# A fused attention and mixture-of-experts block: the last three experts computed for both token groups in one product, and the second group's tokens turned and routed earlier

**Profiler page.** How to read it: one execution, slowest core, us unless ns; L and a number is a source line. 1 busy time by engine, 2 the same in 40 slices (tenths; PEclk the granted TensorE clock), 3 DMA queues, 4 the chain that set the end, 5 groups by cost and what they waited for, 6 DMA issues and landing times.

```text
span 144.7 us, 4475 instructions; the slowest of 8 cores (144.1 to 144.7 us)
## 1 busy us (share of the span) xinstructions
PE 130.6 (90%) x1832; PEld 95.4 (66%) x1832; DVE 117.3 (81%) x232; ACT 97.3 (67%) x185; POOL 31.6 (22%) x47
## 2 busy tenths in 40 slices
PE   7978999898999889998889988899999999999970
PEld 4422666555556555564655555688899999999960
DVE  5069989999999999999999999755476876467872
ACT  3345448999997999998797989999534661313500
POOL 7923970071507260001020001120010200001000
PEclk9999999999999999999999999999999999999998
DMA  4581446733154400000000000000000000000101
GB/s 93 144 180 36 95 146 146 192 102 111 40 168 113 109 5 1 5 1 5 0 5 3 5 0 5 1 5 5 0 2 0 5 0 0 5 0 0 36 2 36
DMA packets 6211, 6.54 MB, mean 45 GB/s; under 512 B 1648, under 2 KB 4208, under 8 KB 6192
## 3 DMA queue, kind: packets, MB, share of 16 engines
q1 hardware_dynamic: 5360, 5.74, 15.1%
q10 hardware_dynamic: 832, 0.53, 1.7%
HBM read 4.20 MB, written 0.26 MB: 31 GB/s over the span
## 4 chain that ended last, share of the span: by engine, by line
PE 62%; ACT 23%; issue 6%; DVE 6%; DVEq 0%; ACTq 0%
ACT probs L785 20%; PE psO L557 12%; PE wide L535 8%; PE psO L682 7%; PE wide L640 6%; PE wide L641 5%; PE wide L642 5%; PE psO L470 4%; PE wide L508 4%; DVE maxima L902 4%; PE psM L535 3%; PE psM L682 2%; PE psO L476 1%; PE psM L476 1%; DVE KX L891 1%
## 5 line engine op out<-in xcount | busy, mean ns | idle before, releaser
L902 DVE TENSOR_REDUCE maxima<-wide 128x2 f32<-128x1024 f32 x64 | 74.2, 1207 | 1.4 <-PE wide L508 1.2
L785 ACT ACTIVATE probs<-wide 128x512 f32<-128x512 f32 x74 | 42.7, 603 | 6.1 <-PE psM L535 2.6
L557 PE MATMUL psO<-probs,VX 128*32 128x128 f32 x1024 | 39.4, 278 | 1.6 <-ACT turned_sb L799 0.4
L535 PE MATMUL wide<-QX,KX 32*128 32x256 f32 x180 | 30.9, 323 | 3.4 <-ACT probs L785 0.9
L508 PE MATMUL wide<-KX,QX 32*128 32x512 f32 x128 | 31.8, 497 | 1.4 <-DVE KX L891 1.4
L557 PEld LDWEIGHTS psO<-probs,VX 128*32 128x32 f32 x1024 | 24.8, 109 | 10.5 <-ACT probs L785 4.2
L535 PEld LDWEIGHTS wide<-QX,KX 32*128 32x128 f32 x180 | 18.6, 183 | 13.3 <-ACT probs L785 12.5
L785 ACT ACTIVATE probs<-psM 128x512 f32<-128x512 f32 x38 | 23.0, 604 | 2.7 <-PE wide L535 1.6
L865 ACT ACTIVATE silu_sb<-wide 128x512 f32<-128x512 f32 x16 | 9.6, 599 | 18.5 <-PE wide L642 18.4
L535 PE MATMUL psM<-QX,KX 32*128 32x256 f32 x76 | 18.9, 328 | 2.1 <-ACT probs L785 0.8
L640 PE MATMUL wide<-x1T_hi,w_hi 128*128 128x256 f32 x64 | 19.5, 305 | 0.0
(11 more groups left out here) (128 smaller groups left out, 133.4 us busy)
## 6 DMA issues: line engine op xcount, KB each, us to landing
w_in<-w SPq DMA_DIRECT2D x8, 256.0 KB, 3.6
w_sb<-w SPq DMA_DIRECT2D x8, 128.0 KB, 3.6
KX<-k_parts SPq DMA_DIRECT2D x3, 256.0 KB, 3.8
xT_sb<-xT SPq DMA_DIRECT2D x2, 256.0 KB, 2.8
QX<-turned_max SPq DMA_DIRECT2D x32, 1.0 KB
KX<-k_parts ACTq DMA_DIRECT2D x3, 128.0 KB, 2.7
QX<-q_parts SPq DMA_DIRECT2D x3, 128.0 KB, 2.6
xres_sb<-xres SPq DMA_DIRECT2D x1, 256.0 KB, 3.7
```

The lines of the kernel that those rows point to most:

```text
L535: last = nc.tensor.matmul(score_bank(n, head)[:, k * G:(k + 1) * G], KX[rows, at, keys], QX[rows, at, g * G:(g + 1) * G], start=True, stop ...
L557: last = nc.tensor.matmul(psO[at:at + VCOLS, pg % 2 * P:(pg % 2 + 1) * P], VX[:, j * KT + k, 2 * pair + head, :], probs[:, n % PBUF, head ...
L785: nc.scalar.activation(probs[:, n % PBUF, head * KT:(head + 1) * KT].rearrange("p h t -> p (h t)"), score_bank(n, head), ACT.Exp, scale=SC ...
L902: nc.vector.tensor_reduce(maxima[:, pg % 2, half, :, tile], wide[max_buffer("maxima", m)][:, :].rearrange("p (h k) -> p h k", h=2), AX_X, ...
```

**Timings so far.**

- median of 3 runs: 146.62 us (146.38 to 147.33)
- profiled execution: 146.93 us, span of its slowest core 144.7 us (cores 144.1 to 144.7)
- TensorE, busy share of the span: 130.6 us, 90%
- VectorE / ScalarE / GpSimd: 117.3 us, 81% / 97.3 us, 67% / 31.6 us, 22%
- TensorE busy from 105 to 140 us: 5.00 us of every 5.00 us, granted clock 1.00
- `up_times` (L1065) x16: 689 ns each
- `add_expert` (L1077), from one `down` bank: 346 ns each, two a step
- silu (L865) x16: 599 ns each
- table load of ScalarE: 1283 ns each; two of them surround the exp of the second group's router
- last matmul starts / last instructions: 139.55 us / 144.7 us

**Reference program.**

```python
def attention(x, w_qkv, w_out):            # 16 heads of 8
    q, k, v = split(x @ w_qkv)
    return merge(softmax(q @ k.T / sqrt(8)) @ v) @ w_out

def experts(x, router_w, w13, w2):         # E=8 experts, H=128, I=256, top K=2
    probs = softmax(einsum("bsh,eh->bse", x, router_w))
    weights, indices = top_k(probs, 2)
    weights = weights / (weights.sum(-1, keepdims=True) + 1e-6)
    gate, up = split(einsum("bsh,ehi->bsei", x, w13), 2)
    y = einsum("bsei,eih->bseh", silu(gate) * up, w2)
    return (take(y, indices) * weights[..., None]).sum(axis=2)

x = layernorm(x + attention(x))            # x: (4, 1024, 128)
x = layernorm(x + experts(x))
```

**Modification.** Experts 0 to 4 stay as they were for each group. For experts 5, 6 and 7, one step now computes one block of 128 hidden columns for both groups (512 token columns) in place of two blocks for one group (256 each). The 16 steps become: five of group 0, six of both groups (the first of each pair is followed by the `down` of group 0, the second by that of group 1), five of group 1. `down` trails by 2 steps, not 4. The second group's norm stands ahead of `up_times(3)`; its turning stands after `up(4)`, ahead of `down(2)`, where it stood between `gate(5)` and `up(5)`; the routing product stands in step 5, not 6; and the tokens of group 1 are first read by `gate(5)`, not `gate(8)`.

```diff
--- before.py
+++ after.py
@@ -75,7 +75,26 @@
 TAKEN = 2
 BLOCKS = NI // P
 STEPS = GROUPS * NX
-DLAG = 4
+ALONE = 5
+DOUBLES = range(ALONE, 2 * NX - ALONE)
+
+
+def step_at(f):
+
+    if f < ALONE:
+        return 0, f, None
+    if f in DOUBLES:
+        e, block = divmod(f - ALONE, BLOCKS)
+        return block, ALONE + e, block
+    return 1, f - DOUBLES.stop, None
+
+
+def slots_of(g):
+
+    return [f for f in range(STEPS) if step_at(f)[0] == g]
+
+
+DLAG = 2
 HBUF = 6
 SILUS = 4
 NORMS = 2 * GROUPS * GT
@@ -642,7 +661,11 @@
                 return nc.tensor.matmul(target, low, high_t, start=False, stop=True)
 
             def gate_or_up(f, which):
-                g, e = divmod(f, NX)
+                g, e, block = step_at(f)
+                if block is not None:
+                    cols = slice(which * NI + block * P, which * NI + (block + 1) * P)
+                    both = (x[:, :, :].rearrange("p g t -> p (g t)") for x in (x1T_hi, x1T_lo))
+                    return three_passes(psB[f % BUFFERS][:, which * BANK:(which + 1) * BANK], w13_hi[:, e, cols], w13_lo[:, e, cols], *both)
                 tokens = x1T_hi[:, g, :], x1T_lo[:, g, :]
                 for blk in range(BLOCKS):
                     cols = slice(which * NI + blk * P, which * NI + (blk + 1) * P)
@@ -651,8 +674,8 @@
                 return last
 
             def gate(f):
-                if f % NX == 0:
-                    pe.wait_ge(x1T_split, f // NX + 1)
+                if f in (0, ALONE):
+                    pe.wait_ge(x1T_split, 1 if f == 0 else 2)
                 if f == 0:
                     pe.wait_ge(w_split, NX)
                     pe.wait_ge(max_done, ENTRIES)
@@ -670,16 +693,20 @@
 
             def down(f):
 
-                e = f % NX
+                g, e, block = step_at(f)
                 if f == 0:
                     pe.wait_ge(out_copied, PGS)
-                pe.wait_ge(h_done, f + 1)
+                pe.wait_ge(h_done, f + (2 if block == 0 else 1))
                 if f == NX + 1:
                     pe.wait_ge(ranked_ready, GROUPS)
                 need(pe, y_added, (f if f <= NX else f - 1) * GT)
                 for t in range(GT):
                     for blk in range(BLOCKS):
-                        last = nc.tensor.matmul(y_bank(f, t), hT[:, f % HBUF, blk, t * P:(t + 1) * P], w2_sb[:, e, blk, :],
+                        if block is None:
+                            tokens = hT[:, f % HBUF, blk, t * P:(t + 1) * P]
+                        else:
+                            tokens = hT[:, (f - block + blk) % HBUF, g, t * P:(t + 1) * P]
+                        last = nc.tensor.matmul(y_bank(f, t), tokens, w2_sb[:, e, blk, :],
                                                 start=(blk == 0), stop=(blk == BLOCKS - 1))
                     last.then_inc(y_ready, 1)
 
@@ -734,13 +761,13 @@
                 if f == 2:
                     project_out(1)
                 if f == 5:
-                    turn_x1(1)
-                if f == 6:
                     route(1)
                 if f < STEPS:
                     up(f)
                 if f == 1:
                     turn_att(1)
+                if f == 4:
+                    turn_x1(1)
                 if f >= DLAG:
                     down(f - DLAG)
 
@@ -868,7 +895,7 @@
                 silu(f)
                 if f == 1:
                     copy_attT(1)
-                if f == 5:
+                if f == 4:
                     copy_x1T(1)
                 if f == 6:
                     router_exps(1)
@@ -1061,19 +1088,21 @@
             def up_times(f):
                 dve.wait_ge(silu_done, f + 1)
                 dve.wait_ge(up_ready, f + 1)
-                need(dve, y_ready, (f - HBUF + 1) * GT)
+                if f >= HBUF:
+                    need(dve, y_ready, (f - HBUF + (2 if step_at(f - HBUF)[2] == 0 else 1)) * GT)
                 nc.vector.tensor_tensor(hT[:, f % HBUF], psB[f % BUFFERS][:, BANK:2 * BANK].rearrange("p (b t) -> p b t", b=BLOCKS),
                                         silu_sb[:, f % SILUS], ALU.mult).then_inc(h_done, 1)
 
             def add_expert(f, t):
 
-                g, e = divmod(f, NX)
+                g, e, _ = step_at(f)
+                before = slots_of(g).index(f)
                 dve.wait_ge(y_ready, f * GT + t + 1 if f == STEPS - 1 else (f + 1) * GT)
-                if e == 0:
+                if before == 0:
                     settle()
                 else:
-                    dve.wait_ge(y_added, (f - 1) * GT + t + 1)
-                former = x1_sb if e == 0 else y_sb
+                    dve.wait_ge(y_added, slots_of(g)[before - 1] * GT + t + 1)
+                former = x1_sb if before == 0 else y_sb
                 nc.vector.scalar_tensor_tensor(out=y_sb[:, g, t, :], in0=y_bank(f, t), scalar=shares[:, g, e, t:t + 1],
                                                in1=former[:, g, t, :], op0=ALU.mult, op1=ALU.add).then_inc(y_added, 1)
 
@@ -1086,13 +1115,16 @@
 
             def statistics2(g):
                 for t in range(GT):
-                    dve.wait_ge(y_added, ((g + 1) * NX - 1) * GT + t + 1)
+                    dve.wait_ge(y_added, slots_of(g)[-1] * GT + t + 1)
                     statistics(GROUPS + g, y_sb[:, g, t, :], t)
                 moments(GROUPS + g)
                 add_eps(GROUPS + g)
 
             normalize(TURNS - 1)
             for f in range(STEPS + DLAG):
+                if f == 3:
+                    inverse_root(1)
+                    norm1(1)
                 if f < STEPS:
                     up_times(f)
                 if f == 1:
@@ -1101,20 +1133,17 @@
                         residual_statistics(1, t)
                     moments(1)
                     add_eps(1)
-                if f == 3:
-                    inverse_root(1)
-                    norm1(1)
                 if f >= DLAG:
                     for t in range(GT):
                         add_expert(f - DLAG, t)
-                if f == 6:
+                if f == 7:
                     share(1)
                 if f == 5:
                     rank_logits(1)
                     mark_taken(1)
-                if f == NX + DLAG:
+                if f == slots_of(0)[-1] + DLAG + 1:
                     statistics2(0)
-                if f == NX + DLAG + 2:
+                if f == slots_of(0)[-1] + DLAG + 3:
                     inverse_root(2)
                     norm2(0)
```

**After the run.** Slower: a run takes 0.97% more time than it did.

The changed kernel takes 148.76 us (median of 11 runs), the kernel before in the same comparison 147.33 us (11 runs). The ratio to the kernel before is 1.0097, with a 95% interval of 1.0067 to 1.0127: about 1.4 us slower (0.0097 x 147). The prediction had +0.4 us, 147.0 us against the 146.62 us of the kernel before that it started from. In this comparison the kernel before itself took 0.7 us more than those 146.62 us, so of the 1.8 us between 147.0 and 148.76 us, 0.7 us are the base and 1.0 us what the change cost beyond the forecast.

The account below looks back on a forecast made before the run. The prediction took TensorE, busy without a break through all expert steps, to bound the kernel. Its terms, -0.55 - 0.1 + 0.95 + 0.25, were summed to about +0.5 us, likeliest 147.0 us, range 145.9 to 148.1 us.

Parts of the forecast that it names:

- The wait for the second group's tokens: At gate(5), TensorE waits about 0.9 to 1.0 us for group 1's tokens, needed earlier; the norm should be ready by then.
- What the wide products save: In six double steps, 36 products of 512 columns at 0.213 to 0.224 us save 0.4 to 0.8 us, 0.55 us likeliest.
- The late adds: VectorE's adds after the two table loads and behind the first group's final norm delay down products, 0.25 us together.
- Two `down` products moved between gates: Two more down products stand between gates instead of in the closing row, worth perhaps 0.1 us.
- No extra loss at the end: The closing chain after the last product is unchanged.
- strongest way to end slower: 512 columns cost exactly two of 256; gate(5) wait and late adds reach 1.6 us: 148.2 us; slower by over 1%: 0.16.
- The shorter lag: down trailing by 2 leaves VectorE less slack; two adds each hold a down product back by 0.1 to 0.2 us.

**Why the prediction was wrong in size, and right in its largest term.**

The prediction's terms add up to +0.55 us; it called that about +0.5 us and gave 147.0 us, only 0.4 us above the 146.62 us of the kernel before. It held a change within 1% most likely. Measured were +1.4 us, a ratio of 1.0097 (1.0067 to 1.0127), and 148.76 us, above its range of 145.9 to 148.1 us. That the time lies above the range is in part the base: the kernel before took 147.33 us beside it, and 146.62 + 1.4 us would have been 148.0 us, just inside. The loss itself is 2.5 times the sum of the terms. The main cause is a wait of TensorE in front of the first product that reads both groups: the split tokens of the second group are needed three steps sooner, but their chain (turning, copy, high part, low part, 2.02 us) was moved by less than one step, and only one `down` of 0.81 us runs under it. TensorE stood still for 1.05 us there. With four double steps in place of six, so that the first of them comes one step later, this wait was gone and the kernel took 1.0012 times the time of before; with all six kept and only the turning put half a step sooner, 0.70 us of the wait went and the expert steps became 0.72 us shorter. The second cause is the `down` product of step 8, which starts 0.36 us late, because VectorE's add that frees its bank stands behind ScalarE's two table loads, and which costs 0.47 us in all; with the routing product alone put back in step 6 the kernel took 1.0065 times the time of before. With the later first double step and the routing product in step 6 together it took 0.9981 (0.9972 to 0.9990), so these two waits are the loss.

- **The wait for the second group's tokens: right.** The prediction put it at 0.9 to 1.0 us from the durations of the old chain; it measured 1.05 us, and the norm was ready in time, as forecast (109.32 us for a turning at 110.80 us).
- **What the wide products save: the step that failed most.** The prediction compared the distance of two products of 256 columns, 0.117 us, with 256 columns at 2.4 GHz, 0.107 us, and held that a product of 512 pays the difference of 0.010 us once at most (0.224 us), or not at all (0.213 us). It gave the 36 wide products 0.55 us. In the trace products of 512 columns start 0.230 us apart, at a granted clock of 1.00. The excess over the arithmetic grows with the columns, from 0.010 us at 256 to 0.017 us at 512, so two of 256 cost only 0.005 us more than one of 512: 36 x 0.005 = 0.2 us at most, and 6 x 0.02 = 0.12 us by the length of the steps (2.28 us against 2.30 us). A kernel with no double step and one with four differed by no more than 0.06 us in their expert steps. The Trainium skill, TensorE: Matmul & The Clock Gate, section Back-to-back issue gap, gives for the gap of an isolated matmul, in nanoseconds at 2.4 GHz, columns over 2.4 plus 2.5: 109 and 216 ns. The trace's 117 and 230 ns lie above both, and the trace decides; the difference between two narrow products and a wide one is 2.5 ns by the page and 5 ns in the trace, and by the page the saving would be 36 x 2.5 ns = 0.09 us, an estimate.
- **The late adds: a right place, the wrong reason, half the size.** The prediction gave 0.25 us to two late adds, one behind the two table loads and one behind the first group's final norm, and blamed the lag of 2. The one behind the table loads, in step 8, cost 0.47 us by itself. That cost does not come from the lag: with the lag still 2 and the routing product back in step 6 it vanished. At either lag, `down` in step 8 needs the add that VectorE does in step 7 behind that step's `up_times`. The add behind the first group's final norm held nothing up: from the `down` of step 10 on TensorE waits for no add. ScalarE starts its two table loads for the router's exp right behind the silu of step 6, wherever the routing product stands. From the start of that silu to the end of the add it takes 5.28 us, and the silu starts 0.20 us after the gate of step 6 is through. From the end of this gate to the `down` of step 8 TensorE took 5.76 us before (113.35 to 119.11 us) and 5.26 us after (116.42 us to 121.68 us, when it was due), less than those 5.48 us. Most of the missing 0.5 us is the routing product: in step 6 it held the next product of `up` back by 0.36 us and, with the switch to another kind of product, the one after that by 0.08 us, and so had padded exactly this stretch. The loads measured 1.28 us each; the Trainium skill, ScalarE activation tables: per-element evaluation and per-set limits, section What a function is on this engine, gives 1283 ns between functions of different sets, and the trace agrees (1283 ns).
- **Two `down` products moved between gates, 0.1 us: right.** Behind the last gate, where `down` follows `down`, one takes 0.96 us, between gates 0.89 us (0.81 us and a slower start of the next gate), so two of them bring 0.14 us.
- **No extra loss at the end: right.** On core 0 the span ends 5.0 us after the start of the last product, before and after (139.12 to 144.1 us, 140.51 to 145.5 us), and in the changed kernel, with its lag of 2, the closing products ran without a wait.
- **The sum.** Predicted -0.55 - 0.1 + 0.95 + 0.25; the traces give -0.15 - 0.14 + 1.05 + 0.47 = +1.23 us of the 1.36 us by which the expert steps grew. Of the rest, 0.08 us is the `down` of step 9, which starts its weight load late (0.89 us from its start to the next gate in place of 0.81). By its times this is a late add too: on core 0 the add of the step before ends at 124.11 us and the weight load starts at 124.22 us; no run isolates it. The remaining 0.05 us was not itemised. The prediction had named this outcome as its strongest way to end slower: nothing saved by the wide products, and the wait and the late adds at 1.6 us. They measured 1.05 + 0.47 + 0.08 = 1.60 us, against about 0.15 us saved.
- **The shorter lag: harmful in a place that the prediction did not name.** The kernel before with only the lag shortened to 2 took 1.0024 times as long (1.0008 to 1.0039), since the norm of the second group then stands ahead of an add in step 3. The change had moved the norm, and that wait did not occur in it. A single part of a change put in alone can cost what the whole does not.

**What to carry to other kernels.**

Before a size is blamed on a fixed cost per instruction, it has to be seen at two sizes: one distance alone cannot tell a cost per instruction from a rate below the nominal one. Here it was both: of the 0.010 us only about 0.005 us came once per product. Where an engine runs without a break, a consumer that is moved forward waits for its producer chain: the chain's length (here 2.02 us) less the work of TensorE beside and behind the turning that still stands between (0.2 + 0.8 us) is the wait (about 1.0 us; it measured 1.05 us). And a small product that looks like mere cost can be the padding that hides another engine's table loads: when it is moved, the stretch from the loads to the next consumer is to be summed again.

**What the runs showed of the hardware.**

- Matmuls with the two 4-byte operands of this kernel, 128 rows deep, start 0.117 us apart at 256 columns and 0.230 us apart at 512, at a granted clock of 1.00 (2.4 GHz): 0.46 and 0.45 ns a column, not the 0.417 ns of the arithmetic. The 256 columns more cost 0.113 us, 0.44 ns each. Why, no run here shows.
- On core 5 of the changed kernel the mean granted clock was 0.81 from 140 to 142 us, below the level of 2.4 GHz it had held through the expert steps, with TensorE busy for all of the 2 us before, and its last two `down` blocks started 0.62 us apart instead of 0.52. On core 4 it was 0.81 as well, and on the other six cores it stayed at 1.00. It costs about 0.1 us at the very end of the core that is shown in the page and takes no part in the 1.36 us, which were read on core 0.

The last two starts on core 5 of the changed kernel, in the timeline, and the window from 140 to 142 us (busy time of each engine, then the granted clock, 0.81, the DMA share and GB/s):

```profile
140.16 0.79 PE L709 MATMUL psO<-w_sb,hT 128*128 128x128 f32 x4
140.78 0.71 PE L709 MATMUL psM<-w_sb,hT 128*128 128x128 f32 x4
```

```profile
140.00:142.00 2.00, 1.49 (x11) 1.26 (x9) 1.45 (x7) 0.00 (x0) 0.00 (x0) 0.81 0.04 14
```
